# Last score block of a graph attention layer by halves of the query nodes, with the order after it rearranged

## The edit

The last score block (j = 7, g = 1) leaves the common loop. Its scores are made, mixed and taken to the exponential in eight pieces: four heads for the first 512 queries, then four heads for the last 512. The value products of its first half are issued ahead of the last ones of the block before. ScalarE, not VectorE, copies the sums of the first head group, and waits on the count of value products. The transposes back, the projection and dummy matmuls are interleaved per half. The eight dummy matmuls ahead of the fourth layer go; three `softmax_adj` stand ahead of the transposes in place of two, and the later ones move up by one. ScalarE takes two `penalty` tiles ahead of the exponentials of the logits, spreads `exp_adj` between the norms, and copies `ca` ahead of the second scaled row in place of after it. Two small VectorE operations (`w3a`, `b3`) move back.

```diff
-    for j, g in BLOCKS:
+    for j, g in BLOCKS[:-1]:
         for h in range(HG * g, HG * g + HG):
             use(h % 2, "score", j, h)
+    for u in range(2):
+        use(u, "last", u)
+    LAST = len(BLOCKS) - 1
+    EARLY = 2
...
+        def last_score(q):
+            unit, slot = ((0, 0), (1, 0), (0, 1), (1, 1), (0, 0), (0, 1), (1, 0), (1, 1))[q]
+            return U[unit][:, slot * HALF:(slot + 1) * HALF], q // HG, q % HG
+
+        def wait_mixed(eng, q):
+            if q in (5, 7):
+                wait_read(eng, "last", (q - 5) // 2)
+            else:
+                eng.wait_ge(last_mixed, q + 1 - (q > 5))
...
 # ScalarE
-            for b, (j, g) in enumerate(BLOCKS):
+            for b, (j, g) in enumerate(BLOCKS[:-1]):
...
-            u = wait_full(act, "pv", 1)
+            for q in range(2 * HG):
+                i, h4 = q // HG, q % HG
+                s = score_tile(LAST * HG + h4)[:, i * HALF:(i + 1) * HALF]
+                wait_mixed(act, q)
+                nc.scalar.activation(s, s, ACT.Exp).then_inc((last_weights, weights)[i], 1)
+                if q == HG - 1:
+                    act.wait_ge(out_half, 1)
+                    u = U[uses["pv", 0][0]]
+                    nc.scalar.activation(tmpT[:, 0:HALF], u[:, 0:HALF], ACT.Copy).then_inc(tmp_half, 1)
+            act.wait_ge(tile_used, T * H - HG)
+            freed(nc.scalar.activation(tmpT[:, HALF:N], u[:, HALF:N], ACT.Copy), "pv", 0)
+            act.wait_ge(tile_used, T * H)
+            u = U[uses["pv", 1][0]]
             freed(nc.scalar.activation(hT[:, HALF:N], u[:, HALF:N], ACT.Copy), "pv", 1)
...
-            exp_adj(0)
-            for k in range(NH):
+            def out_turned(k):
                 u = wait_full(act, "oT", k)
                 freed(nc.scalar.activation(hT[:, k * HALF:(k + 1) * HALF], u[:, 0:HALF], ACT.Copy), "oT", k)
-            for j in range(1, 4):
-                exp_adj(j)
-            for g in range(3):
-                normalise(3, g, x)
+            out_turned(0)
+            exp_adj(0)
+            out_turned(1)
+            exp_adj(1)
+            normalise(3, 0, x)
+            exp_adj(2)
+            normalise(3, 1, x)
+            exp_adj(3)
+            normalise(3, 2, x)
...
+            for j in range(EARLY):
+                penalty(j)
...
-            penalty(0)
+            penalty(EARLY)
             u = wait_full(act, "rho")
...
-            for j in range(1, T):
+            for j in range(EARLY + 1, T):
                 penalty(j)
...
-                    if (h, j) == (0, 2):
+                    if (h, j) == (0, 1):
                         act.wait_ge(tile_used, W0)
                         freed(nc.scalar.activation(caT[:, :], U[2][:, :], ACT.Copy), "ca")
...
 # TensorE
             def attend(b, k):
...
-                if k == 0:
+                if b == LAST:
+                    pe.wait_ge(*((last_weights, HG), (weights, T * H))[k])
+                elif k == 0:
                     pe.wait_ge(weights, (b + 1) * HG)
...
-            attend(len(BLOCKS) - 2, 1)
+            last_scores(0)
+            attend(LAST - 2, 1)
+            for q in range(1, HG):
+                last_scores(q)
+            attend(LAST - 1, 0)
+            last_scores(HG)
+            last_scores(HG + 1)
+            last_scores(HG + 2)
+            last_scores(HG + 3)
+            attend(LAST, 0)
+            attend(LAST - 1, 1)
...
             pe.wait_ge(tmp_half, 1)
             turn_out(0, 0)
-            attend(len(BLOCKS) - 1, 0)
-            attend(len(BLOCKS) - 1, 1)
...
+            pe.wait_ge(hT_half, 1)
             turn_out(0, 1)
+            attend(LAST, 1)
             made("pv", 0)
             turn_out(1, 0)
+            turn_back(0)
             made("pv", 1)
             turn_out(1, 1)
-            for k in range(NH):    # turn back, then project, both halves
...
-            keep_clock(WARM[3])
+            project_out(0)
+            keep_clock(WARM[6], U[2][:, HALF:HALF + P])
+            turn_back(1)
+            keep_clock(WARM[4], U[2][:, HALF:HALF + P])
+            project_out(1)
+            keep_clock(WARM[4], U[2][:, HALF:HALF + P])
             softmax_adj(0)
             softmax_adj(1)
-            features_up(3, "hT", 3, between=lambda: softmax_adj(2))
+            softmax_adj(2)
+            features_up(3, "hT", 3, between=lambda: softmax_adj(3))
...
-            softmax_adj(3)
+            softmax_adj(4)
...
-            softmax_adj(4)
+            softmax_adj(5)
...
-            for j in range(5, T):
+            features(3)
+            for j in range(6, T):
                 softmax_adj(j)
-                if j < 7:
-                    features(j - 2)
-            for t in range(5, T):
+                features(j - 2)
+            for t in range(6, T):
                 features(t)
...
 # VectorE
-            u = wait_full(dve, "pv", 0)
-            V.tensor_copy(tmpT[:, 0:HALF], u[:, 0:HALF]).then_inc(tmp_half, 1)
-            freed(V.tensor_copy(tmpT[:, HALF:N], u[:, HALF:N]), "pv", 0)
+            def mix_last(q):
+                u, i, h4 = last_score(q)
+                n, h = LAST * HG + h4, H - HG + h4
+                dve.wait_ge(last_full, q + 1)
...
+                ins = V.scalar_tensor_tensor(score_tile(n)[:, i * HALF:(i + 1) * HALF],
+                                             pm[:, bass.ds(sign[h] + ((T - 1) % 2) * 2 * N + i * HALF, HALF)],
+                                             wabs[:, h:h + 1], u, ALU.mult, ALU.add)
...
+            for q in range(2 * HG):
+                mix_last(q)
             dve.wait_ge(pv_bank, 1)
-            V.tensor_copy(hT[:, 0:HALF], U[uses["pv", 1][0]][:, 0:HALF]).then_inc(pv_half, 1)
+            V.tensor_copy(hT[:, 0:HALF], U[uses["pv", 1][0]][:, 0:HALF]).then_inc(hT_half, 1)
...
+            out_scaled(0)
+            out_scaled(1)
             add_wo(0)
```

More of the change, by code:

```diff
@@ L286, in graph_layers @@
         pv_bank = sem("pv_bank")
+        last_full = sem("last_full")
+        last_mixed = sem("last_mixed")
+        last_weights = sem("last_weights")
+        hT_half = sem("hT_half")
+        out_half = sem("out_half")
         tmp_half = sem("tmp_half")
@@ L756, in features_up, with keep_clock @@
                 filled(last, *key)
-            def keep_clock(count):
+            def keep_clock(count, out=U[3][:, 0:P]):
                 for _ in range(count):
-                    pe.matmul(U[3][:, 0:P], ident[:, :], ident[:, :], start=True, stop=True)
+                    pe.matmul(out, ident[:, :], ident[:, :], start=True, stop=True)
             keep_clock(WARM[0])
@@ L893, in attend @@
                     last.then_inc(tile_used, HG)
-                elif b == len(BLOCKS) - 1:
-                    last.then_inc(pv_bank, 1)
+                elif b >= LAST - 1:
+                    last.then_inc((out_half, pv_bank)[b - LAST + 1], 1)
             pe.wait_ge(stacked, 192)
             pe.wait_ge(ones_row, 1)
-            for b, (j, g) in enumerate(BLOCKS):
+            for b, (j, g) in enumerate(BLOCKS[:-1]):
                 if j == 0:
@@ L923, in _, with last_scores @@
                         attend(b - 1, 0)
-            attend(len(BLOCKS) - 2, 1)
-            pe.wait_ge(tile_used, T * H - HG)
-            pe.sem_inc(full[uses["pv", 0][0]], 1)
+            def last_scores(q):
+                u, i, h4 = last_score(q)
+                if q < 2:
+                    wait_free("last", q)
+                elif q >= HG:
+                    wait_mixed(pe, (0, 2, 1, 3)[q - HG])
+                h = H - HG + h4
+                ins = pe.matmul(u, ks[0:KS + 1, h, N - P:N], half(qs[0:KS + 1, h, :], i), start=True, stop=True)
+                ins.then_inc(last_full, 1)
+            last_scores(0)
[9 more added lines that the diff above has]
+            attend(LAST - 1, 1)
+            for k in range(2):
+                pe.sem_inc(full[uses["last", k][0]], 1)
+                pe.sem_inc(full[uses["pv", k][0]], 1)
             def turn_out(k, g):
@@ L934, in turn_out, with turn_back @@
                     filled(last, "oN", k)
-            pe.wait_ge(tmp_half, 1)
-            turn_out(0, 0)
-            attend(len(BLOCKS) - 1, 0)
-            attend(len(BLOCKS) - 1, 1)
[L940 to L947, removed]
-            for k in range(NH):
+            def turn_back(k):
                 u = wait_free("oT", k)
@@ L953, in _, with project_out @@
                 filled(last, "oT", k)
-            for k in range(NH):
+            def project_out(k):
                 u = wait_free("wo", k)
@@ L963, in _ @@
                 filled(last, "wo", k)
-            keep_clock(WARM[3])
+            pe.wait_ge(tmp_half, 1)
+            turn_out(0, 0)
+            pe.wait_ge(hT_half, 1)
+            turn_out(0, 1)
+            attend(LAST, 1)
+            made("pv", 0)
+            turn_out(1, 0)
+            turn_back(0)
+            made("pv", 1)
+            turn_out(1, 1)
+            project_out(0)
[4 more added lines that the diff above has]
```

(36 more changed lines are left out.)

## What the kernel has to compute

```python
def _L2_gnn_ref(h, edge, adj_mask, W_q, W_k, W_v, W_e, W_o):   # h [8,1024,128], edge = adj
    q, k, v = ...                                               # 8 heads of 16
    scores = einsum('bhid,bhjd->bhij', q, k) / sqrt(16) + edge_bias    # edge_bias = edge * W_e[h]
    scores = where(adj_mask[:, None], scores, -inf)
    attn = softmax(scores, axis=-1)
    out = einsum('bhij,bhjd->bhid', attn, v)
    return out @ W_o.T

def _L3_gnn_ref(inputs, adj, adj_seq, W, w1, b1, w2, b2, alpha, bias):   # adj_seq = adj
    coefs_adj = softmax(adj_seq, axis=-1)
    def head(...):
        fts = inputs @ Wh
        logits = (fts @ w1h + b1h)[:, :, None] + (fts @ w2h + b2h)[:, None, :]
        coefs_logits = softmax(leaky_relu(logits, 0.2) - 1e9 * (1 - adj), axis=-1)
        coefs = ah * coefs_logits + (1 - ah) * coefs_adj
        return elu(coefs @ fts + bh + inputs)
    return mean over the 4 heads

x = x + _L2_gnn_ref(relu(layernorm(x)), adj, adj, ...)
x = x + _L3_gnn_ref(relu(layernorm(x)), adj, adj, ...)
```

## The kernel as it stood

| | |
|---|---|
| median of 3 runs | 311.38 us (310.27 to 312.28) |
| profiled execution, its own time | 311.45 us |
| span of its slowest core (the profile is of this one) | 309.6 us |
| spans of the eight cores | 305.8 to 309.6 us |
| granted TensorE clock, mean, by core | 0.987 to 0.999 |
| TensorE matmul busy | 282.1 us (91%) |
| VectorE busy | 256.4 us (83%) |
| ScalarE busy | 224.3 us (72%) |
| GpSimd busy | 128.5 us (42%) |
| sum over the neighbours, L1024 matmuls | 57.7 us |

### One profiled run, no edit

One profiled execution on the slowest core, in us unless ns is written; L12 is line 12 of the kernel. 1 busy time (PEld: TensorE's weight loads), 2 busy tenths in 40 slices (PEclk: granted clock), 3 DMA queues, 4 the chain that ended last, 5 costly groups with the idle time before them and its releaser, 6 DMA issues.

```text
span 309.6 us, 4350 instructions; the slowest of 8 cores (305.8 to 309.6 us)
## 1 busy us (share of the span) xinstructions
PE 282.1 (91%) x1582; PEld 156.4 (51%) x1582; DVE 256.4 (83%) x425; ACT 224.3 (72%) x271; POOL 128.5 (42%) x75
## 2 busy tenths in 40 slices
PE   5899999898999899798899989978999999999992
PEld 4355646733443344621111111136643779999992
DVE  1725799886999999999999999977345969999985
ACT  1664748757998887588888888857669766979612
POOL 1591289630000000699988889991760000000000
PEclk9599999999999999999999999999999999999999
DMA  6999600003799500000000000000005200000001
GB/s 159 322 313 347 211 0 0 3 10 130 161 134 135 72 4 0 2 4 0 0 0 3 0 0 2 1 0 0 2 2 185 88 0 2 0 3 0 2 0 68
DMA packets 7096, 18.32 MB, mean 59 GB/s; under 512 B 914, under 2 KB 1458, under 8 KB 7074
## 3 DMA queue, kind: packets, MB, share of 16 engines
q1 hardware_dynamic: 7076, 18.06, 22.6%
HBM read 15.70 MB, written 2.13 MB: 58 GB/s over the span
## 4 chain that ended last, share of the span: by engine, by line
DVE 41%; PE 40%; issue 11%; ACT 4%; DMA 2%; POOL 1%; DVEq 0%; POOLq 0%
PE U L1024 18%; DVE ring L1302 11%; DVE ring L1245 7%; DVE U L1253 6%; PE U L738 5%; DVE adjN L1302 5%; DVE stat L1137 3%; PE U L972 3%; PE U L715 3%; PE U L1020 2%; ACT adjT L632 2%; DMA xin<-x_tiles 2%; POOL stat L431 1%; DVE st L1070 1%; PE U L873 1%
## 5 line engine op out<-in xcount | busy, mean ns | idle before, releaser
L1024 PEld LDWEIGHTS U<-stacks,ring 128*128 128x128 f32 x512 | 57.6, 192 | 1.4 <-issue 1.4
L1024 PE MATMUL U<-stacks,ring 128*128 128x129 f32 x512 | 57.7, 275 | 0.0
L1302 DVE SCALAR_TENSOR_TENSOR ring<-pm,col,U 128x1024 f32<-128x1024 f32 x44 | 53.1, 1274 | 0.2 <-issue 0.2
L450 POOL TENSOR_SCALAR m<-adjT 128x1024 f32<-128x1024 f32 x8 | 29.1, 3633 | 54.4 <-DVE mneg L1263 53.2
L620 ACT ACTIVATE ring<-ring 128x1024 f32<-128x1024 f32 x44 | 46.5, 1057 | 6.8 <-DVE ring L1302 1.6
L511 ACT ACTIVATE ring<-U 128x1024 bf16<-128x1024 f32 x48 | 45.5, 1028 | 7.5 <-PE U L878 3.6
L715 PE MATMUL U<-stacks 97*128 97x512 bf16 x128 | 38.7, 384 | 8.9 <-DVE ring L1302 5.5
L873 PE MATMUL U<-adjN,misc 128*128 128x512 bf16 x128 | 35.5, 379 | 2.6 <-DVEq L1226 1.5
L738 PE MATMUL U<-adjT,hN 128*128 128x512 f32 x64 | 32.6, 647 | 3.6 <-ACT hN L506 3.6
L715 PEld LDWEIGHTS U<-stacks 97*128 97x128 bf16 x128 | 7.4, 97 | 48.5 <-DVE ring L1302 30.8
L1245 DVE TENSOR_TENSOR ring<-ring 128x1536 bf16<-128x1536 bf16 (+2 forms) x40 | 29.6, 755 | 1.9 <-ACT ring L511 1.3
(11 more groups left out here) (185 smaller groups left out, 456.6 us busy)
## 6 DMA issues: line engine op xcount, KB each, us to landing
adjT<-adj_cols SPq DMA_DIRECT2D x8, 512.0 KB, 10.6
adjN<-adj_rows SPq DMA_DIRECT2D x8, 512.0 KB, 18.2
stacks<-scratch_qk_parts SPq DMA_DIRECT2D x12, 256.0 KB, 13.0
scratch_qk_parts<-misc SPq DMA_DIRECT2D x2, 768.0 KB, 5.3
misc<-scratch_rho SPq DMA_DIRECT2D x3, 512.0 KB, 4.8
late_sb<-late SPq DMA_DIRECT2D x1, 900.0 KB, 20.5
xin<-x_tiles SPq DMA_DIRECT2D x2, 256.0 KB, 6.1
tmpT<-scratch_rho SPq DMA_DIRECT2D x1, 512.0 KB, 5.7
```

The lines of the kernel that those rows point to most:

```text
L450: nc.gpsimd.tensor_scalar(m0[:, :], adjT[:, j, :], 0.0, MASKED, ALU.is_equal, ALU.mult).then_inc(m0_ready, 1)
L1024: return pe.matmul(acc_of(h, t), ring[:, j, t * P:(t + 1) * P], vals[:, j, h, :], start=(j == 0 and t in (0, 3, 6)), stop=(j == T - 1), sk ...
L1302: ins = V.scalar_tensor_tensor(score_tile(n), pm[:, bass.ds(sign[h] + (j % 2) * 2 * N, N)], wabs[:, h:h + 1], u[:, :], ALU.mult, ALU.add)
```

## On the chip

The edit saved 0.57% of the run time.

The changed kernel takes 309.71 us (median of 13 runs, 307.7 to 310.48) against 311.29 us before (13 runs, 310.11 to 312.28). The ratio is 0.9943, with a 95% interval of 0.9928 to 0.9957: about 1.8 us faster, and clear of noise. Some executions of every kernel here fall into a slower state of the chip (one took 333.26 us where the median of that kernel is 311.4), and all medians, ratios and averages are of the executions outside it.

A forecast was written before the change was run, and what follows sets the result against it. It held that no single engine bounds the place of the change, whose worth is how far the last stage's start moves: 0.4 + 0.3 + 1.1 = 1.8 us at most, taken as 1.7; 311.4 - 1.7 = 309.7 us, range 308.4 to 311.2.

The forecast's parts named there:

- a sum of 1.7 to 1.8 us: Start of the last stage: 0.4 + 0.3 + 1.1 = 1.8 us sooner at most, 1.7 us after VectorE's feature tiles.
- the first projection: Tail of the last score block: the first output projection comes about 1.7 us sooner.
- the second: Tail of the last score block: the second output projection comes under 1 us sooner.
- the first edge product: First edge softmax product on TensorE: starts near 212.3 us, not 214.60, with eight dummy matmuls of 1.79 us gone.
- Most of those 2.3 us are not handed on: Ahead of the transposes: a third edge softmax product of about 1.8 us leaves the logits only about 0.4 us sooner.
- ScalarE's early penalties: ScalarE ahead of the scaling: two penalties done early let the rho transfer end last, so scaling starts 0.3 us sooner.
- the logits' 0.4: Fourth layer's logits, and with them the row of rho: about 0.4 us sooner.
- the copy one place earlier: ScalarE: copying the edge products (0.91 us) ahead of the second scaling, half of 2.17 us, gains another 1.08 us.
- Its way to the other side: TensorE pauses around the transposes, its granted clock falls for some microseconds: about 313 us; slower by over 1% got 0.05.

## Afterwards

### Why the prediction was right in its number and wrong in its path

The main cause of the 1.8 us: from the first edge softmax product to the base products (the matmuls that read ScalarE's copy of the edge products and open the last stage) TensorE has 24.4 to 24.6 us of work. The change starts this work 1.65 us sooner, at 86.3 in place of 87.95 us from a core's first score mix, and closes the last gap in it, 0.53 us of waiting for ScalarE's copy. On the median core the base products and all behind them come 2.25 us sooner. Neither half gives this alone. With the halved last block but ScalarE's order as before, and the clock kept up by filler matmuls, the base products came at 113.2 us, where the kernel before has 113.15 and the changed one 110.9. With ScalarE's order changed but the last block whole, on the kernel before, they came at 112.45. With everything but the halved block they came at 113.1.

Point by point:

- *The prediction said 309.7 us; measured 309.71.* That the number fits so closely is luck: its errors offset each other. It had a sum of 1.7 to 1.8 us for the start of the last stage; that start gained 2.25 us on the median core, of which 1.8 is left in the time of the slowest.
- *It said that the first projection comes 1.7 us sooner and the second less than 1 us.* Measured 2.4 and 0.35 us. Right in kind: the first half of the queries leaves the tail, the second hardly moves.
- *It said that the first edge product starts 2.3 us sooner, since the eight dummy matmuls of 1.79 us go.* Measured 1.65 us. The norm that this product needs did begin 2.25 us sooner, but the eight dummy matmuls have eleven successors, four of them (0.89 us in the chain of waits) right ahead of the edge products. With the last block whole but all else changed, the first edge product came 0.5 us later than before.
- *The step that failed: "Most of those 2.3 us are not handed on", since a third edge product in front of the transposes holds back the logits.* The logits were held back even more than forecast (0.0 us moved, not 0.4). But all of the 1.65 us that TensorE had won was handed on: a product done early is one less to do later, and TensorE's work sets the start of the base products. With the third product put back behind the transposes the logits came 1.7 us sooner and the base products only 0.2. The prediction had written that TensorE is nearly gapless over this stretch and then followed the chain of waits through the logits and rho instead.
- *It gave ScalarE's early penalties 0.3 us beside the logits' 0.4, on the reading that rho's transfer ends almost with the penalties.* This term was too small. Rho's first scaling moved by 1.2 us with the logits unmoved. The prediction had read the landing from the slowest core. After the change the scaling began 3.7 to 4.3 us behind the issue on six cores and 5.1 to 5.2 on two, where 5.1 on every core before was the end of the penalties, not of the transfer.
- *It gave the copy one place earlier 1.08 us.* Measured 1.05 on ScalarE (from the first scaling to the copy, 2.1 before and 1.05 after). With this copy alone put back, the base products began 25.65 us behind the first edge product in place of 24.6, again 1.05 us.
- *Its way to the other side was a fall of the granted clock.* It did not come at the place in question in the changed kernel. One core of its profile had one elsewhere, at the start of the third layer's scores, where the change edits nothing (clock 0.57 over four microseconds, 1.2 us lost); no core of the profile before had. At the end of TensorE's stretch a fall came as soon as ScalarE's moves were undone: with a gap of 2.24 us ahead of the base products the clock fell on five of eight cores, the base products took 5.2 us in place of 3.5, and the kernel was at 1.0073 of before. With the gap filled by dummy matmuls the base products took 3.4 us and the kernel 0.999 of before. So the mechanism was real, at another place than the one the prediction named (the transposes).

The Trainium skill, "Perfetto Trace Analysis", section "Optimization Strategy", says to look for the gaps on the engine that binds within the stretch in question and to ask what ends them. The trace bears it out: the only gap of the stretch was 0.53 us, and the chain of waits alone, which names what ended that gap, let one forget the 24.6 us of work in front of it.

What stays open: why the slowest core gains less than the others. The median core of the profiled executions gained 2.25 us and the kernel 1.8. In the profiled execution after, the two slowest cores have causes that show: on both, rho's transfer landed late, and their base products came 25.8 and 25.9 us behind the first edge product, not 24.6; one of them had also lost 1.2 us to the clock at the start of the scores. But this does not account for the kernel's time. With the third edge product put back behind the transposes neither thing shows in the profile, and yet the average core took 2.35 us less than before over the runs and the slowest 1.8, as in the changed kernel. In the same way ScalarE's two moves alone gave 0.5 us on the average core and nothing on the slowest, and the kernel with the whole last block took 0.3% longer with an average core as before. No run separates this from the spread of the loading phase, where the cores come up to 3.8 us apart, or from clock falls that were not traced.

### What to carry to other kernels

A chain of waits names the last thing that was waited for. Before pricing a shortening of that chain, add up the work of the engine that it joins, from where it last started without a gap: the gain ends where this work ends, and here two changes that gave nothing and 0.7 us alone gave 2.25 together. Count work that is moved to an earlier place on a gapless engine as handed on in full, even when it delays the first consumer. Read an asynchronous transfer's landing on all cores, as an engine that is busy until later hides how early, and how unevenly, it arrives.

### What the runs showed of the hardware

- A TensorE gap of 2.24 to 2.25 us ahead of a burst was enough for the granted clock to fall to about half (0.51 over three microseconds on core 1) on five of eight cores, and not on the other three with the same gap. Gaps of 0.81 to 1.63 us at the same place did it on none. The burst of 3.5 us then took 5.2 us. Eleven dummy matmuls in the gap kept the clock at 1.00 on all eight. The Trainium skill, "TensorE: Matmul & The Clock Gate", section "HAM oscillation — how this bites in real kernels", says that a wait between bursts of matmuls can make the next burst start at the lower clock; these rows agree.
- At the start of the third layer's scores the granted clock fell too (0.57 over four microseconds on core 2 of the changed kernel) and cost such a core 1.2 us. TensorE had idled there 0.57 and 0.99 us at a time, as it had on core 3, whose clock stayed at 1.00. It came on nine of 64 traced cores: on none of the kernel before or of ScalarE's moves alone, on one in the changed kernel, on up to three in its variants. The code there is the same in all of them, and whether the change has a part in it is not shown.
- The broadcast of rho from DRAM (512 KB) was the same issue on all cores, but in the changed kernel the scaling behind it began 3.7 us after the issue on the quickest core and 5.2 us on the slowest.
